# The low-weight term of the last 64 features as pairs of 64-partition matmuls

### What does this kernel compute?

```python
# token embedding, then one layer of complex-valued attention (12 heads of 16), then:
def moe_ffn(x2d, gw, w1, w2):               # E = 8 experts, K = 2
    logits = x2d @ gw
    vals, idx = jax.lax.top_k(logits, K)
    gsc = jax.nn.softmax(vals, axis=-1)
    cw = jnp.zeros((T, E), x2d.dtype).at[jnp.arange(T)[:, None], idx].add(gsc)
    def body(acc, xs):
        w1e, w2e, cwe = xs
        y = jax.nn.gelu(x2d @ w1e, approximate=False) @ w2e
        return (acc + cwe[:, None] * y, None)
    ...
for i in range(L):                          # L = 4, H = 12, DK = 64
    nx = t5_layer_norm(h, ln1[i])
    q = (nx @ attn_q[i]).reshape(b, s, H, DK)
    k = (nx @ attn_k[i]).reshape(b, s, H, DK)
    v = (nx @ attn_v[i]).reshape(b, s, H, DK)
    scores = jnp.einsum('bqhd,bkhd->bhqk', q, k) + bias
    attn = jax.nn.softmax(scores, axis=-1)
    ctx = jnp.einsum('bhqk,bkhd->bqhd', attn, v).reshape(b, s, H * DK)
    h = h + ctx @ attn_o[i]
    nx = t5_layer_norm(h, ln2[i])
    y = jax.nn.relu(nx @ ffn_wi[i]) @ ffn_wo[i]
    if i in MOE_LAYERS:                     # layers 1 and 3
        y = y + moe_ffn(nx.reshape(-1, d), gate_w[mi], moe_w1[mi], moe_w2[mi]).reshape(b, s, d)
    h = h + y
return t5_layer_norm(h, ln_f)
```

### What was edited?

The fifth term of every output tile in queries, keys, values and FFN inputs, low weights times the tail, becomes 64 partitions high: for the even tile on partitions 0 to 63 and for the odd tile on partitions 64 to 127, with the tail's high part copied there into a fourth plane of `xs`. The low weights times the low part of the tail are no longer added. Both tiles' banks are taken together, the two half-height terms are issued first, and then the four full-height terms of each tile. In values, the pending products of an earlier image are now issued ahead of both tiles instead of between them. The projections of the complex attention keep the old form.

```diff
--- before.py
+++ after.py
@@ -280,7 +280,7 @@
         w2 = [sb(f"w2_{i}", [128, KT, 2 * D], F32R) for i in range(2)]
         raw = sb("raw", [128, 2, 2 * F])
         xn = [sb(f"xn{i}", [128, 2, NT]) for i in range(2)]
-        xs = [sb(f"xs{i}", [128, 3, NT], F32R) for i in range(2)]
+        xs = [sb(f"xs{i}", [128, 4, NT], F32R) for i in range(2)]
         qk = sb("qk", [128, 2, KT, NT])
         vtok = sb("vtok", [128, B, F])
         prob = sb("prob", [S, HALF_B, H, S])
@@ -566,6 +566,23 @@
                 return [(w_hi[:, 0, cols], x[:, 0]), (w_hi[:, 0, cols], x[:, 1]), (w_lo[:, 0, cols], x[:, 0]),
                         (w_hi[:, 1, cols], x[:, 2]), (w_lo[:, 1, cols], x[:, 2])]
 
+            def paired(outs, hi, lo, x, cols, flip, full):
+
+                def term(out_ap, w, v, first, last):
+                    return mm(out_ap, v, w, first, last) if flip else mm(out_ap, w, v, first, last)
+
+                for g in range(2):
+                    row = slice(TAIL * g, TAIL * g + TAIL)
+                    term(outs[g], lo[row, 1, cols[g]], x[row, 2 + g], True, False)
+                for g in range(2):
+                    term(outs[g], hi[:, 0, cols[g]], x[:, 0], False, False)
+                    term(outs[g], hi[:, 0, cols[g]], x[:, 1], False, False)
+                    term(outs[g], lo[:, 0, cols[g]], x[:, 0], False, False)
+                    term(outs[g], hi[:, 1, cols[g]], x[:, 2], False, True).then_inc(full, 1)
+
+            def m_cols(m):
+                return slice(m * 128, (m + 1) * 128)
+
             def column_sums(src, full):
                 product(bank_d()[:, 0:NT], [(mean_w[:, :], src[:, 0, :]), (mean_w[0:TAIL, :], src[0:TAIL, 1, :])], full)
 
@@ -711,18 +728,16 @@
                     flush()
                     for i in range(2):
                         pe.wait_ge(chunk_split, chunks_until("qkv", layer, i))
-                        for m in range(KT):
-                            product(bank_a()[:, 0:NT],
-                                    split_pairs(wqkv[:, 0, i], wqkv[:, 1, i], xs[hf], slice(m * 128, (m + 1) * 128)), a_full)
+                        for m in range(0, KT, 2):
+                            outs = [bank_a()[:, 0:NT], bank_a()[:, 0:NT]]
+                            paired(outs, wqkv[:, 0, i], wqkv[:, 1, i], xs[hf], [m_cols(m), m_cols(m + 1)], False, a_full)
                 elif name == "v":
                     b = stage[3]
                     pe.wait_ge(chunk_split, chunks_until("qkv", stage[2], 2))
-                    for n in range(2):
-                        cols = slice(n * F // 2, (n + 1) * F // 2)
-                        tok = slice(b * S, (b + 1) * S)
-                        pairs = split_pairs(wqkv[:, 0, 2], wqkv[:, 1, 2], xs[hf][:, :, tok], cols)
-                        product(bank_a()[0:S, 0:F // 2], [(x, w) for w, x in pairs], a_full)
-                        flush()
+                    flush()
+                    tok = slice(b * S, (b + 1) * S)
+                    outs = [bank_a()[0:S, 0:F // 2], bank_a()[0:S, 0:F // 2]]
+                    paired(outs, wqkv[:, 0, 2], wqkv[:, 1, 2], xs[hf][:, :, tok], [slice(0, F // 2), slice(F // 2, F)], True, a_full)
                 elif name == "scores":
                     b = stage[3]
                     if b == 0:
@@ -778,9 +793,10 @@
                         pe.wait_ge(x_ready, x_ready_after(("scale", hf, "ln2", layer)))
                     pe.wait_ge(chunk_split, chunks_until("w1", layer, blk))
                     w = w1[ffn_no(layer, blk) % 2]
-                    for m in range(KT):
-                        product(bank_a()[:, 0:NT], split_pairs(w[:, 0], w[:, 1], xs[hf], slice(m * 128, (m + 1) * 128)), a_full)
-                        if m == 1:
+                    for m in range(0, KT, 2):
+                        outs = [bank_a()[:, 0:NT], bank_a()[:, 0:NT]]
+                        paired(outs, w[:, 0], w[:, 1], xs[hf], [m_cols(m), m_cols(m + 1)], False, a_full)
+                        if m == 0:
                             flush()
                 elif name in ("y_tail", "y_main"):
                     layer, blk = stage[2:4]
@@ -946,6 +962,7 @@
 
             def split_x(hf):
                 x, z = xn[hf], xs[hf]
+                nc.vector.tensor_copy(z[TAIL:128, 3, :], x[TAIL:128, 1, :])
                 done(nc.vector.tensor_copy(z[:, 0:3:2, :], x[:, :, :]))
                 nc.vector.tensor_tensor(z[:, 1, :], x[:, 0, :], z[:, 0, :].bitcast(F32), ALU.subtract)
                 nc.vector.tensor_tensor(z[TAIL:128, 2, :], x[TAIL:128, 1, :], z[TAIL:128, 2, :].bitcast(F32),
```

### Where does the old version spend its time?

How to read it: one execution, slowest core, us unless ns; L and a number is a source line. 1 busy time by engine, 2 the same in 40 slices (tenths; PEclk the granted TensorE clock), 3 DMA queues, 4 the chain that set the end, 5 groups by cost and what they waited for, 6 DMA issues and landing times.

```text
span 895.6 us, 16522 instructions
## 1 busy us (share of the span) xinstructions
PE 779.2 (87%) x6890; PEld 715.9 (80%) x6890; DVE 608.5 (68%) x1122; ACT 340.8 (38%) x665; POOL 325.9 (36%) x181
## 2 busy tenths in 40 slices
PE   8787469789688999899989969978979998999995
PEld 8673458678686989899888867768879898999995
DVE  0444784938558667659999857575665866699985
ACT  1064702244225234255444324432343352544430
POOL 3024650414418313034656124333362321345420
PEclk9886556999699699999999989977987999999996
DMA  6212030000122010023443220012022000333300
GB/s 173 70 37 63 1 98 1 1 1 1 46 79 62 22 42 2 1 63 89 142 121 92 63 71 1 1 36 63 27 63 62 2 1 1 97 90 97 89 1 19
DMA packets 33321, 44.63 MB, mean 50 GB/s; under 512 B 4160, under 2 KB 24032, under 8 KB 33248
## 3 DMA queue, kind: packets, MB, share of 16 engines
q1 hardware_dynamic: 31744, 43.29, 16.8%
q10 hardware_dynamic: 1504, 0.29, 0.2%
HBM read 43.17 MB, written 0.41 MB: 49 GB/s over the span
## 4 chain that ended last, share of the span: by engine, by line
PE 66%; DVE 19%; POOL 5%; ACT 4%; issue 4%; DMA 2%; SPq 0%; DVEq 0%; ACTq 0%
PE pd L556 30%; PE pa L556 30%; PE ps L556 5%; DVE xs L949 2%; POOL w L501 2%; DVE mx L939 1%; PE pa L587 1%; DVE sq L956 1%; DVE xn L990 1%; DVE prob L1117 1%; POOL prob L507 1%; DVE half_bits L966 1%; DVE xs L950 1%; DVE newton L970 1%; DVE newton L971 1%
## 5 line engine op out<-in xcount | busy, mean ns | idle before, releaser
L556 PE MATMUL pa<-xs,w 128*128 128x264 f32 x1290 | 178.8, 297 | 21.2 <-DVE xs L951 11.4
L556 PEld LDWEIGHTS pa<-xs,w 128*128 128x128 f32 x1290 | 170.2, 198 | 25.3 <-DVE xs L951 12.1
L556 PE MATMUL pd<-wide,w 128*128 128x264 f32 x1200 | 166.6, 299 | 13.8 <-issue 10.7
L556 PEld LDWEIGHTS pd<-wide,w 128*128 128x128 f32 x1200 | 160.2, 202 | 15.5 <-issue 11.9
L501 POOL TENSOR_TENSOR w<-raw,w 128x1536 fp32r<-128x1536 f32 (+1 forms) x40 | 97.0, 2426 | 153.8 <-ACT w L838 152.3
L905 ACT ACTIVATE qk<-pa 128x264 f32<-128x264 f32 x240 | 90.8, 391 | 139.6 <-PE pa L556 123.7
L507 POOL TENSOR_TENSOR prob<-prob,mx 66x792 f32<-66x792 f32 x36 | 55.7, 1552 | 163.2 <-DVE mx L939 163.1
L1142 DVE TENSOR_TENSOR wide<-qk,wide 128x792 fp32r<-128x792 f32 x80 | 97.2, 1216 | 2.8
L806 ACT ACTIVATE qk<-pa 128x264 f32<-128x264 f32 x102 | 40.0, 392 | 119.2 <-PE pa L556 119.2
L513 POOL TENSOR_TENSOR prob<-prob,rc 66x792 f32<-66x792 f32 x36 | 55.6, 1546 | 57.1 <-DVE rc L945 57.1
L1141 DVE CAST wide<-qk 128x792 fp32r<-128x792 f32 x80 | 62.6, 783 | 20.0 <-ACT qk L905 19.4
(11 more groups left out here) (124 smaller groups left out, 1126.2 us busy)
## 6 DMA issues: line engine op xcount, KB each, us to landing
raw<-in_moe_w_dram SPq DMA_DIRECT2D x16, 576.0 KB, 4.1
raw<-in_moe_w_dram SPq DMA_DIRECT2D x16, 384.0 KB, 3.5
raw<-in_moe_w_dram SPq DMA_DIRECT2D x32, 192.0 KB, 4.0
raw<-in_attn_o_dram SPq DMA_DIRECT2D x4, 576.0 KB, 4.1
raw<-in_ffn_wo_dram SPq DMA_DIRECT2D x4, 576.0 KB, 4.1
vtok<-in_patches_dram SPq DMA_DIRECT2D x1, 1536.0 KB, 9.4
raw<-in_attn_q_dram SPq DMA_DIRECT2D x4, 384.0 KB, 3.4
raw<-in_attn_q_dram SPq DMA_DIRECT2D x8, 192.0 KB, 3.9
```

Source lines behind the costliest of these rows:

```text
L556: return nc.tensor.matmul(out_ap, lhsT, rhs, start=first, stop=last)
```

### How fast was the old version?

| what | value |
|---|---|
| median of 3 runs | 907.62 us (897.51 to 913.97) |
| the profiled execution's own time | 897.92 us |
| span of its profile | 895.6 us |
| granted TensorE clock, mean | 0.883 of full |
| TensorE matmul busy | 779.2 us (87%), 6890 instructions |
| VectorE busy | 608.5 us (68%) |
| ScalarE busy | 340.8 us (38%) |
| GpSimd busy | 325.9 us (36%) |

### What did the forecast say?

The prediction took TensorE to bound the kernel where the change acts. Its sum was 907.6 + 50 (height changes) - 3 (values) + 5 (copy) - 12 (absorbed) = about 947 us, range 915 to 972.

### Did it help?

New time over old: 1.0704, so slower.

The changed kernel took 959.49 us (median of 10 runs, 956.81 to 973.98) against 908.0 us (10 runs, 893.59 to 919.92): ratio 1.0704, 95% interval 1.0636 to 1.0771. The ratio compares only the executions that lie within 1.5% of the fastest of their kernel, so it is larger than the 1.057 of the two medians. The profiled execution's span is 959.6 us, 64.0 us over the one before; the medians are only 51.5 us apart, because the profiled execution before was one of the quicker ones.

What follows compares the result with a forecast made beforehand.

Steps and rivals of the forecast that it cites:

- The height change costs about 0.2 us at full clock: TensorE, queries, keys and FFN inputs: each switch between full-height and half-height matmuls leaves a hole of about 0.2 us.
- The halves stream side by side: Tail terms on TensorE: two half-height matmuls overlap, so a pair takes 0.12 to 0.17 us instead of 0.24 us.
- The prediction's own sign for it: Complex scores: 132-column instructions on alternating row groups cost 75 ns each, 66-column ones on one row group 62 ns.
- the forecast of 0.3 us a pair: Queries, keys and FFN inputs: 0.4 + 0.15 - 0.24 = +0.3 us for each of 168 pairs, about +50 us.
- The copy, +5 us: VectorE: one more 64-partition copy ahead of each of 18 splits, most of which TensorE waits for, +5 us.
- Values, -3 us: Values: mostly following half-height scores, 32 pairs save some 0.1 us each, -3 us.
- Absorbed by waits, -12 us: TensorE, idle 13% of the span: some loss absorbed where it waits anyway, and holes perhaps shorter, -12 us.

### Why was the prediction right?

Slower, and by about the amount forecast: 947 us was predicted and 959.5 us measured. The main cause of the loss is the change between full-height matmuls (on 128 partitions) and half-height ones (on 64), two for each pair of output tiles in queries, keys and FFN inputs. A wait for a PSUM bank, which the prediction missed, added to it.

Four kernels show it, all with the extra copy and the moved products of the values. They differ in the height of the last terms and in when the second bank is taken; with the bank taken late, these terms stand in the middle of the pair and no longer at its start:

| | second bank late | both banks early |
|---|---|---|
| full-height terms | 902.4 us | 940.6 us |
| half-height pairs | 965.6 us | 959.5 us (the changed kernel) |

The changes of height alone cost 63 us, the early banks alone 38 us, both together 57 us. The kernel before took 908.7 us beside the first three.

**The height change costs about 0.2 us at full clock: right.** The prediction read a hole of 0.2 us from a mean and reckoned +0.3 us a pair (0.4 for two holes, 0.15 for the pair, less the 0.24 of two full terms). With half-height pairs and no bank wait a pair cost 0.28 us: FFN stages of 30 matmuls took 4.45 to 4.49 us against 3.63 us. With both halves on the same partitions, so that nothing is gained, a stage took 4.80 us, 0.20 us for each of 6 changes, and with the number of changes doubled 5.99 us, 0.20 us for each of 12. At a change of height the next weight load starts about 0.09 us after the stream has ended and takes 0.11 us more before its matmul.

The Trainium skill, TensorEngine Tiling (Array Packing), Key Properties, says that changing the tiling mode drains TensorE; the load that starts 0.09 us after the end of the stream agrees. The Trainium skill, TensorE: Matmul & The Clock Gate, Step-by-step: what each phase is for, lets a weight load run ahead of a matmul in flight if the row groups don't conflict or the background buffer takes it; the full-height stream, one matmul every 0.12 us, agrees, but across a change of height the load came only after the stream had ended.

**The halves stream side by side: right.** The weight loads of the two halves of a pair lie 0.003 us apart, and 0.108 us apart when both halves are on the same partitions; then a pair takes 0.10 to 0.12 us more. That is the gain, and it pays back less than a third of the 0.39 us of two changes. The prediction's own sign for it was weak: it divided the busy time of the complex scores by the instructions on one tile name, and its 75 ns for 132 columns is no less than the 0.06 us that a stream of 0.12 us for 264 columns would take. The timeline of the kernel before shows the overlap, as the instructions on a second tile stand between them:

```profile
63.11 0.28 PE L556 MATMUL ps<-qk 32*66 32x132 f32 x2
63.18 0.28 PE L556 MATMUL pa<-qk 32*66 32x132 f32 x2
63.23 0.28 PE L556 MATMUL ps<-qk 32*66 32x132 f32 x2
```

Four instructions start within 63.23 - 63.11 = 0.12 us, 0.03 us each.

**The wait for the bank: missing from the sum.** Three banks rotate. In the old order a tile needs the bank of three tiles ago. Now a pair takes two at once, and the second one belongs to the first tile of the pair just before, which has only 4 matmuls (0.48 us) behind it. Before the next load can start, its last matmul's record must end (0.28 us), ScalarE must copy it (0.39 us), and about 0.1 us passes at each handover. With full-height terms and both banks taken early this wait alone brought the kernel to 940.6 us, ratio to the kernel before 1.040 (1.027 to 1.054); an FFN stage took 4.34 us instead of 3.63, 0.36 us for each of two waits. In the changed kernel the two costs don't add up, as both hold up the same first load of a pair: the load began 0.11 us after ScalarE's copy had ended. An FFN stage with the untouched stage ahead of it took 1.19 us more than before, 0.40 us a pair, where the changes alone cost 0.82 us and the waits alone 0.71 us. So the forecast of 0.3 us a pair was right for the changes and too low for the kernel. Taking the halves back to full height leaves 38 of the 57 us, and taking the bank late leaves all of the loss.

**The copy, +5 us: too high.** With full-height terms and the second bank taken late, neither it nor the moved products of the values can be told from zero (ratio 0.998, 0.993 to 1.004).

**Values, -3 us: about 1 us at full clock.** The record of ten of their matmuls is 1.93 us long instead of 1.96, 1 us over 32 pairs. In the profiles values still grew by 7.3 us, as the granted clock was 0.80 while they ran and not 0.93; the kernel with full-height terms and the second bank late has the same growth (71.9 us at 0.81), so the halves are not its cause.

**Absorbed by waits, -12 us: not shown at this size.** TensorE's waits over 0.15 us fell by 9.9 us against the profile of the kernel before, and by 4.4 us against that of the kernel with full-height terms and the second bank late (106.0 to 101.6 us). Its idle time as a whole, 116.4 us before and 115.7 after, hardly changed.

So the misses are small and partly cancel: the missing wait made the kernel slower, and the copy and the values took less than reckoned. That the total stayed in the stated range is in part luck: had the 38 us of the wait come on top of the 965.6 us of the changes alone, it would have been about 1004 us. FFN inputs, queries and keys together grew by 55.9 us against the profile of the kernel before. Against the kernel with full-height terms and the second bank late they grew from 238.0 to 295.6 us, +57.6 us, in profiled executions that differ by 52.7 us, and the waits account for the difference.

### What carries over to other kernels?

Half-height matmuls on the two halves of the array do overlap, but in a stream of full-height ones each pair pays for a change of height on both sides. That lost here with 264 columns, where the gain was 0.10 to 0.12 us and the price 0.39 us. Scattered one pair at a time, half-height matmuls were slower than the full-height form; whether they would pay if they stood together in a stretch of their own, no run here shows. And whoever takes two buffers of a rotation at once should ask when the younger was last in use: with three banks, the pair shortened the time for its copy from ten matmuls to four.

### What did the runs show of the hardware that was not expected?

The kernel with the most changes of height ran longest at the lower level of TensorE's clock. After a wait of 2.00 us the queries and keys of the kernel before took 9.10 us at a mean granted clock of 0.81. With four changes of height a pair, after a wait of 2.40 us, they took 20.08 us at 0.51. The longer wait is not the reason: with full-height terms and the second bank late they took 9.11 us at 0.81 after a wait of 2.40 us. In five of the eight such stages of the kernel with four changes a pair they took 20 us, where 12.1 us is the time at full clock, and one of the five had no wait ahead of it. So doubling the changes added 143 to 149 us (981.0 and 986.9 us to 1130.2 us, the quickest executions), where 400 changes at 0.195 us account for 78. With two changes a pair the clock went both ways: 0.54, 0.60 and 0.84 in three such stages of one kernel. That the holes keep the clock down is what the runs suggest; no run held the holes and changed the clock, so it is not shown.
